# One AdaLN block on eight cores: combine weights from tanh, and the tail of each half in more and shorter steps

## The chip, the cores and the metric

The kernel runs on the 8 cores of one Trainium2 chip, one batch row of 512 tokens per core, without any exchange between the cores. Each core has TensorE (PE), VectorE (DVE), ScalarE (ACT), GpSimd (POOL), SyncE (SP, which here only issues DMAs) and its DMA queues. Each engine takes its instructions strictly in the order of the program; engines are coupled by semaphores alone. The metric is the device time of the slowest core in microseconds, as the median of several executions.

## The reference

One transformer block with adaptive layer norms. x has shape (8, 512, 128), f32 throughout.

```python
mod = (silu(c) @ wmod).reshape(8, 6, 1, -1)
h = layernorm(x) * (1 + ca) + sa
x = x + ga * delta_rule_attention(h)        # 16 heads of 8, gated recurrence over 512 tokens
h = layernorm(x) * (1 + cb) + sb
x = x + gb * ffn(h)

def ffn(X):                                 # D_MODEL 128, 16 heads, 8 experts, TOP_K 2, D_FF 256
    X = X + softmax_attention(rmsnorm(X, norm1_w)) @ wo
    h2 = rmsnorm(X, norm2_w)
    probs = softmax(h2 @ router_w)
    topw, topi = top_k(probs, 2)
    topw = softmax(topw)                    # a softmax over the two best probabilities
    combine = sum(one_hot(topi, 8) * topw[..., None], axis=1)
    shared = swiglu(h2, sh_gate, sh_up, sh_down)
    spec = einsum('etd,te->td', every_expert(h2), combine)
    return X + shared + spec
```

All eight experts are computed for every token; `combine` (512 x 8, two entries other than zero per token) weighs them.

## The kernel before

The program has two parts. The first, up to about 119 us, is the recurrence and is not touched. The second is softmax attention and the experts, and its order on every engine comes from one list `order`, built before any instruction is issued. Each engine runs through that list in a loop of its own (`for kind, a, b in order`) and issues only the kinds that it has work for. So moving one entry moves the work of several engines at once.

*Attention windows.* The 512 tokens are two halves of 256 query tokens; per half there are 8 pairs of heads, so 16 turns. `attention_window(w)` lists four places i = 0 to 3 (`NU` = 4). Each place ends with a score tile of turn w: TensorE multiplies (L1494), VectorE takes the row maximum (`row_maximum`, L1135). At place 2, before that tile, stand for turn w-1: `split` (GpSimd L676 to L679, the four maxima in three bfloat16 parts), `maxima` (a TensorE transposition, copied by ScalarE, L836), the remainder of an expert weight on GpSimd (`weights_low`, L693) and `beside` (GpSimd L687, writes the maxima beside q). Turn w-2 gets its shifted scores (L1519) and exponentials (L843), turn w-3 its value products (L1534). Windows 16 and 17 only drain.

*The tail of a half.* When a half's attention is done, it needs the output projection, the residual, an RMS norm (`rms` on ScalarE, `rms_root` on GpSimd, `rms_scale` on VectorE), a transposition (`h2_rows`), a split into high and low parts (`h2_rest`), the router logits, and then a chain of 22 small VectorE instructions on 128 x 16 or 128 x 2 numbers that gives the combine weights. `combine_rows` transposes them on TensorE, `combine_out` copies them, and SyncE writes 8 KB to DRAM and reads it back spread over all partitions, 8 transfers of 128 KB (L549). The table `TAIL` gives for each entry two numbers. For half 0 it is a slot: slot s stands in window 11 + s // 4 at place s % 4, ahead of that place's other work. Slots from 28 on come after the windows. For half 1 it is the step of the experts.

*Experts.* `expert_steps` counts u. In step u, TensorE computes gate and up product u (18 per half: the shared expert and 8 routed ones, in two pieces), ScalarE its silu (L881), VectorE the product with up (L1237); then come the half 1 entries of `TAIL` with step u. VectorE then weighs product u-1 with the combine weights (`weigh`, L1244), and ScalarE and GpSimd split piece u-2 into a high and a low part (L892, L698). `LAG` steps later follows the down product, which accumulates in PSUM. Gate product u needs VectorE's product u-4, since there are four PSUM banks (`NGU`). A half's weighing waits for its spread weights. `FIRST_WEIGHED` sets from which step on up to two pieces of a half are weighed per step.

PSUM banks 0 to 2 form a ring that scores, maxima and all tail products share; `take` waits for the release of the unit three places earlier.

## Time and profile before

| | us |
|---|---|
| median of 3 runs | 241.4 |
| lowest, highest | 240.45, 241.65 |
| the profiled execution's own time | 239.71 |
| its span on the slowest core (3) | 238.0 |
| spans of the other cores | 234.8 to 237.8 |
| TensorE busy, share of the span | 195.8, 82% |
| VectorE busy | 170.6, 72% |
| GpSimd busy | 139.1, 58% |
| ScalarE busy | 109.7, 46% |

Durations are read from one profiled execution on the slowest core. Its own time is 1.7 us below the median, and 1.7 us above its span. Busy shares are means over stages with different limits, so they tell little of a change that touches the last third; that stretch is read from the timelines of the engines, where the bracket behind a row gives the idle time before it and who ended it. Matmul ends are modelled.

### The profile page before, as it was taken

What the parts mean: (1) busy time and instruction counts of PE and PEld (TensorE: products, weight loads), DVE (VectorE), ACT (ScalarE), POOL (GpSimd) and SP (SyncE); (2) the same over time, 40 slices, a digit from 0 to 9 for tenths busy, and PEclk for the clock granted to TensorE, in tenths of its full rate; (3) what the DMA queues carried; (4) which work ended last, traced back from release to release, by engine and by line L of the source; (5) the groups of instructions that cost most, each with busy time, mean ns of one, the idle gap of its engine ahead of it and who ended that gap; (6) DMA issues with size and microseconds to landing.
All of it is one profiled execution on the core that took longest, in us unless ns stands there. A gap on an engine that the chain in (4) does not pass through costs nothing.

```text
span 238.0 us, 3761 instructions; the slowest of 8 cores (234.8 to 238.0 us)
## 1 busy us (share of the span) xinstructions
PE 195.8 (82%) x1269; PEld 126.9 (53%) x1269; DVE 170.6 (72%) x373; ACT 109.7 (46%) x216; POOL 139.1 (58%) x224
## 2 busy tenths in 40 slices
PE   7796159999999786978788888898888849599993
PEld 7545013434589685924223333343336849499992
DVE  3565899999699863053876787787885576977990
ACT  2227210100211036152647878788689467465760
POOL 2160599595799991030037757758585364466992
PEclk9889555999999997597997999999999988979997
DMA  5200000000000000220590122211220600005001
GB/s 120 82 0 0 1 0 3 0 1 0 0 0 3 0 0 0 53 83 13 163 155 9 60 66 69 66 34 44 61 67 9 172 0 0 0 17 165 3 0 44
DMA packets 9826, 9.32 MB, mean 39 GB/s; under 512 B 1312, under 2 KB 8240, under 8 KB 9808
## 3 DMA queue, kind: packets, MB, share of 16 engines
q1 hardware_dynamic: 9520, 8.69, 13.7%
q10 hardware_dynamic: 288, 0.39, 0.9%
q8 instruction: 10, 0.16, 0.3%
q14 instruction: 8, 0.07, 0.1%
HBM read 7.82 MB, written 1.26 MB: 38 GB/s over the span
## 4 chain that ended last, share of the span: by engine, by line
DVE 40%; PE 34%; POOL 8%; issue 6%; DMA 5%; ACT 5%; DVEq 0%; POOLq 0%; ACTq 0%; SPq 0%
DVE negm L1135 10%; POOL act_lo L698 6%; DVE sh L1057 4%; DVE sprod L1055 4%; PE psum L1353 3%; PE psum L1494 3%; DMA wmod_sb<-wmod 3%; PE psum L1313 3%; PE psum L1534 2%; DMA cb_first<-combine_rows 2%; DVE tb L1038 2%; DVE lm L1029 2%; PE psum L1563 2%; DVE tmp L1028 2%; ACT tb L786 2%
## 5 line engine op out<-in xcount | busy, mean ns | idle before, releaser
L1135 DVE TENSOR_REDUCE negm<-psum 128x1 f32<-128x512 f32 x64 | 40.9, 685 | 11.3 <-PE psum L1494 9.9
L698 POOL TENSOR_TENSOR act_lo<-hid,act_hi 128x256 fp32r<-128x256 f32 x36 | 28.6, 817 | 16.4 <-ACT act_hi L892 16.4
L843 ACT ACTIVATE ex<-psum 128x1024 f32<-128x1024 f32 x32 | 31.8, 1020 | 4.2 <-PE psum L1519 4.0
L1534 PE MATMUL psum<-ex,v_ext 128*32 128x256 f32 x256 | 21.3, 406 | 2.6 <-ACT ex L843 2.5
L1494 PE MATMUL psum<-ks,qs 64*128 64x512 bf16 x64 | 22.6, 394 | 0.7 <-DVE ks L1126 0.4
L1563 PE MATMUL psum<-h_hi,w_hi 128*128 128x256 f32 x72 | 21.7, 301 | 0.4 <-DVE hid L1237 0.4
L1237 DVE TENSOR_TENSOR hid<-psum,ex 128x256 f32<-128x256 f32 x36 | 14.9, 417 | 8.6 <-ACT ex L881 8.3
L1564 PE MATMUL psum<-h_hi,w_lo 128*128 128x256 f32 x72 | 21.0, 292 | 0.0
L1565 PE MATMUL psum<-h_lo,w_hi 128*128 128x256 f32 x72 | 21.0, 292 | 0.0
L892 ACT ACTIVATE act_hi<-hid 128x256 fp32r<-128x256 f32 x36 | 15.0, 416 | 13.1 <-DVE hid L1244 10.8
L1346 PE MATMUL psum<-amp,ident 128*128 128x512 f32 x16 | 11.6, 880 | 9.5 <-POOL amp L624 9.5
L676 POOL CAST mpad<-negm 128x4 bf16<-128x4 f32 x16 | 3.2, 201 | 25.7 <-DVE negm L1135 25.7
L693 POOL TENSOR_TENSOR w_lo<-w_raw,w_hi 128x384 fp32r<-128x384 f32 x18 | 17.9, 996 | 0.5 <-ACT w_hi L858 0.5
L652 POOL TENSOR_TENSOR amp<-py,sh 128x1024 f32<-128x1024 f32 x7 | 17.6, 2542 | 0.2 <-ACT py L772 0.2
L1519 PE MATMUL psum<-qs,ks 64*128 64x256 bf16 x128 | 16.9, 279 | 0.4 <-POOL qs L687 0.4
L1353 PE MATMUL psum<-tb,ident 128*128 128x512 f32 x32 | 15.1, 602 | 0.2 <-DVE tb L1038 0.2
L1563 PEld LDWEIGHTS psum<-h_hi,w_hi 128*128 128x128 f32 x72 | 14.5, 201 | 1.2 <-DVE hid L1237 0.6
L881 ACT ACTIVATE ex<-psum 128x256 f32<-128x256 f32 x36 | 13.4, 373 | 3.4 <-PE psum L1565 3.4
L1564 PEld LDWEIGHTS psum<-h_hi,w_lo 128*128 128x128 f32 x72 | 14.5, 201 | 0.0
L1565 PEld LDWEIGHTS psum<-h_lo,w_hi 128*128 128x128 f32 x72 | 14.4, 201 | 0.0
L1390 PE MATMUL psum<-amp,ident 128*128 128x128 f32 x112 | 13.7, 278 | 0.9 <-POOL amp L652 0.9
L1390 PEld LDWEIGHTS psum<-amp,ident 128*128 128x128 f32 x112 | 12.9, 192 | 1.6 <-POOL amp L652 1.6
(258 smaller groups left out, 458.8 us busy)
## 6 DMA issues: line engine op xcount, KB each, us to landing
w_raw<-w_experts SPq DMA_DIRECT2D x9, 384.0 KB, 3.4
cb_first<-combine_rows SPq DMA_DIRECT2D x8, 128.0 KB, 3.6
ex<-combine_rows SPq DMA_DIRECT2D x8, 128.0 KB, 3.2
score_rows<-parts SPq DMA_DIRECT2D x2, 240.0 KB, 2.6
qs<-score_rows SPq DMA_DIRECT2D x2, 240.0 KB, 4.7
ks<-score_rows SPq DMA_DIRECT2D x2, 240.0 KB, 6.3
wmod_sb<-wmod ACTq DMA_DIRECT2D x1, 384.0 KB, 6.2
score_rows<-parts SPq DMA_DIRECT2D x2, 160.0 KB, 2.1
```

The source lines that it names most:

```text
L652: pool.tensor_tensor(oprod[:, n % NO], py[:, n, :, DH:R].rearrange("p i k -> p k i").unsqueeze(3).broadcast_to([P, DH, C, R]), sh[:, n].re ...
L693: pool.tensor_tensor(w_lo[:, e, piece], w_raw[:, e % 2, piece], w_hi[:, e, piece], ALU.subtract).then_inc(s_wlo, 1)
L698: pool.tensor_tensor(act_lo[:, u % NA, :], hid[:, u % NH, :], act_hi[:, u % NA, :], ALU.subtract).then_inc(s_alo, 1)
L843: act.activation(ex[:, n % NX], psum[:, 3 + 2 * (n % 2):5 + 2 * (n % 2), :], ACT.Exp, scale=SCALE).then_inc(s_ex, 1)
L1135: dve.tensor_reduce(negm[:, w % 2, i // 2, i % 2:i % 2 + 1], ring_bank(u), AX, ALU.max, negate=True).then_inc(s_rel_dve, 1)
L1353: last = pe.matmul(bank(f), ident[:, :], tb[:, f, i].rearrange("p n k r -> p (n k r)"), start=False, stop=(i == C - 1), skip_group_check=True)
L1390: last = pe.matmul(dst, ident[:, :], oprod[:, n % NO, k], start=False, stop=(k == DH - 1), skip_group_check=True)
L1494: pe.matmul(dst, qs[head(g), p, tt * P:(tt + 1) * P], ks[head(g), p, :], start=True, stop=True, tile_position=(64 * g, 0)).then_inc(s_ring, 1)
L1534: last = pe.matmul(bank(7)[at:at + 32, 0:HT], v_ext[:, 2 * j + i, 2 * p + g, :], ex[:, n % NX, g, half_of(i)], start=first, stop=final, ti ...
L1563: pe.matmul(dst, w_hi[:, e, columns], rhs_hi, start=start, stop=False, skip_group_check=True)
L1564: pe.matmul(dst, w_lo[:, e, columns], rhs_hi, start=False, stop=False, skip_group_check=True)
L1565: return pe.matmul(dst, w_hi[:, e, columns], rhs_lo, start=False, stop=stop, skip_group_check=True)
```

## The change

For a half's combine weights the kernel before used the exponentials of logits less the best one, their sum, a second exponential of the difference between the two best probabilities, and its share. The changed one uses ScalarE's tanh in both places: exp(x) as (1 + t) / (1 - t) with t = tanh(x / 2), on 18 numbers (16 logits and the two second-best ones), and the two shares as a half plus and minus half a tanh. The e-to-the-power step on GpSimd (half 1) and its constant go. The steps of VectorE's chain are cut into nine entries where there were seven, and `TAIL` gives other slots to nearly all entries. `LAG` goes from 10 to 9 and `FIRST_WEIGHED` from (3, 5) to (2, 5).

```diff
-    LAG = 10
+    LAG = 9
-    FIRST_WEIGHED = (3, 5)
+    FIRST_WEIGHED = (2, 5)
...
-        TAIL = (("context_rows", 1, 3), ("output_projection", 6, 4), ("residual", 6, 4), ("rms", 7, 6),
...
+        TAIL = (("context_rows", 1, 4), ("output_projection", 3, 5), ("residual", 4, 5), ("rms", 5, 6),
...
-                elif kind == "difference_exp" and a == 1:
-                    pool.wait_ge(s_dd, 2)
-                    pool.tensor_tensor(r1[:, 5, :], e_base[:, 0:TPH], r1[:, 4, :], ALU.pow).then_inc(s_de, 1)
...
-                elif kind == "logits_exp":
+                elif kind == "logits_tanh":
                     act.wait_ge(s_lgm, a + 1)
-                    act.activation(rt[:, 1], rt[:, 0], ACT.Exp).then_inc(s_lge, 1)
-                elif kind == "difference_exp" and a == 0:
-                    act.wait_ge(s_dd, 1)
-                    act.activation(r1[:, 5, :], r1[:, 4, :], ACT.Exp).then_inc(s_de, 1)
+                    act.activation(th[:, 0], lg_less[:, :], ACT.Tanh, scale=0.5).then_inc(s_lge, 1)
+                elif kind == "difference_tanh":
+                    act.wait_ge(s_dd, a + 1)
+                    act.activation(r1[:, 5, :], r1[:, 4, :], ACT.Tanh, scale=0.5).then_inc(s_de, 1)
...
+            def second_logit():
+                link(dve.scalar_tensor_tensor(rt[:, 3], rt[:, 2], -3e38, less, ALU.mult, ALU.add))
+                link(dve.tensor_reduce(second, rt[:, 3], AX, ALU.max))
                 dve.sem_inc(s_lgm, 1)
...
+            def halves():
+                link(dve.tensor_tensor(rt[:, 0], rt[:, 2], rt[:, 4], ALU.add))
+                link(dve.tensor_tensor(rt[:, 1], rt[:, 4], rt[:, 2], ALU.subtract))
+                link(dve.tensor_scalar(rt[:, 0], rt[:, 0], 0.5, None, ALU.mult))
+
+            def exponents(h):
                 dve.wait_ge(s_lge, h + 1)
-                link(dve.tensor_reduce(r1[:, 2, :], rt[:, 1], AX, ALU.add))
+                link(dve.tensor_scalar(th[:, 1], th[:, 0], -1.0, 1.0, ALU.mult, ALU.add))
+                link(dve.reciprocal(th[:, 1], th[:, 1]))
+                link(dve.scalar_tensor_tensor(th[:, 2], th[:, 0], 1.0, th[:, 1], ALU.add, ALU.mult))
+
+            def difference():
+                link(dve.tensor_reduce(r1[:, 2, :], th[:, 2, 0:TPH * E].rearrange("p (t e) -> p t e", e=E), AX, ALU.add))
                 link(dve.reciprocal(r1[:, 2, :], r1[:, 2, :]))
...
+                link(dve.scalar_tensor_tensor(r1[:, 4, :], th[:, 2, TPH * E:], 1.0, r1[:, 2, :], ALU.subtract, ALU.mult))
                 dve.sem_inc(s_dd, 1)
...
+            def combine(h):
                 dve.wait_ge(s_de, h + 1)
-                link(dve.tensor_scalar(r1[:, 6, :], r1[:, 5, :], 1.0, None, ALU.add))
-                link(dve.reciprocal(r1[:, 6, :], r1[:, 6, :]))
-                link(dve.tensor_tensor(r1[:, 7, :], r1[:, 5, :], r1[:, 6, :], ALU.mult))
...
+                link(dve.scalar_tensor_tensor(rt[:, 1], rt[:, 1], 0.5, wide(5), ALU.mult, ALU.mult))
+                link(dve.tensor_tensor(comb[:, :, :], rt[:, 0], rt[:, 1], ALU.add))
                 dve.sem_inc(s_cm, 1)
```

The slots, before and after (half 0 / half 1): projection 6/4 and 3/5, residual 6/4 and 4/5, rms 7/6 and 5/6, rms_scale 9/7 and 9/8, h2_rows 13/8 and 10/10, h2_rest 14/10 and 12/10, logits 15/10 and 12/11, best_logit 15/11 and 13/11, find_first 17/11 and 14/12, find_second 20/11 and 16/13 (its two last instructions now second_place, 17/13, its two first now second_logit, 15/13), halves 18/13 and exponents 19/13 (new), difference 22/12 and 20/13, block_residual 24/24 and 21/24, shares and combine 24/13 and 25/14, now one combine 23/14, combine_rows 29/17 and 24/17, combine_out 30/17 and 25/17.

What it makes of the order on the engines is shown at three places. First VectorE in attention window 15. `negm` are the row maxima, `rt` and `r` the small tiles of the router chain. Before:

```order
L1135 TENSOR_REDUCE negm<-psum 128x1 x3
L1193 SCALAR_TENSOR_TENSOR rt<-rt 128x16
L1194 TENSOR_REDUCE r<-rt 128x2
L1195 TENSOR_TENSOR rt<-rt,r 128x16
L1196 TENSOR_TENSOR rt<-rt,rank 128x16
L1184 TENSOR_REDUCE r<-rt 128x2
L1185 TENSOR_TENSOR rt<-rt,r 128x16
L1202 TENSOR_REDUCE r<-rt 128x2
L1203 RECIPROCAL r<-r 128x2
L1204 TENSOR_TENSOR rt<-rt 128x16
L1205 TENSOR_REDUCE r<-rt 128x2
L1206 SCALAR_TENSOR_TENSOR r<-r 128x2
```

and now (`lg_less` are the logits less the best one, with the second-best behind them, `th` the tanh values):

```order
L1133 TENSOR_REDUCE negm<-psum 128x1
L1172 TENSOR_REDUCE r<-rt 128x2
L1173 TENSOR_TENSOR rt<-rt,r 128x16
L1133 TENSOR_REDUCE negm<-psum 128x1
L1197 TENSOR_TENSOR rt<-rt 128x16
L1198 TENSOR_TENSOR rt<-rt 128x16
L1199 TENSOR_SCALAR rt<-rt 128x16
L1133 TENSOR_REDUCE negm<-psum 128x1
L1204 TENSOR_SCALAR th<-th 128x18
L1205 RECIPROCAL th<-th 128x18
L1206 SCALAR_TENSOR_TENSOR th<-th 128x18
L1133 TENSOR_REDUCE negm<-psum 128x1
```

Before, the window's last three row maxima stood together and the search for the second expert and the difference came behind them. Now eight small instructions stand between the window's four maxima, and find_second's two just ahead of the first.

Second ScalarE in the experts of half 0, from the squares of half 1's RMS norm (`t,sums`) to its transposed rows (`h2T`); `ex<-psum` is a silu, `act_hi` a high part. Before:

```order
L868 ACTIVATE t,sums<-x 128x128 x2
L892 ACTIVATE act_hi<-hid 128x256
L881 ACTIVATE ex<-psum 128x256
L892 ACTIVATE act_hi<-hid 128x256
L881 ACTIVATE ex<-psum 128x256
L874 ACTIVATE h2T<-psum,norm_w 128x256
L876 ACTIVATE h_hi<-h2T 128x256
```

and now:

```order
L866 ACTIVATE t,sums<-x 128x128 x2
L890 ACTIVATE act_hi<-hid 128x256
L879 ACTIVATE ex<-psum 128x256
L890 ACTIVATE act_hi<-hid 128x256
L879 ACTIVATE ex<-psum 128x256
L890 ACTIVATE act_hi<-hid 128x256
L879 ACTIVATE ex<-psum 128x256
L890 ACTIVATE act_hi<-hid 128x256
L879 ACTIVATE ex<-psum 128x256
L872 ACTIVATE h2T<-psum,norm_w 128x256
L874 ACTIVATE h_hi<-h2T 128x256
```

Two silus stood between the squares and h2T; now there are four.

Third VectorE a few steps later, half 1's router chain between weighings (`hid<-hid,cb_first`) and products (`hid<-psum,ex`). Before:

```order
L1188 SCALAR_TENSOR_TENSOR rt<-rt,rank 128x16
L1184 TENSOR_REDUCE r<-rt 128x2
L1185 TENSOR_TENSOR rt<-rt,r 128x16
L1193 SCALAR_TENSOR_TENSOR rt<-rt 128x16
L1194 TENSOR_REDUCE r<-rt 128x2
L1195 TENSOR_TENSOR rt<-rt,r 128x16
L1196 TENSOR_TENSOR rt<-rt,rank 128x16
L1184 TENSOR_REDUCE r<-rt 128x2
L1185 TENSOR_TENSOR rt<-rt,r 128x16
L1244 TENSOR_TENSOR hid<-hid,cb_first 128x256
L1237 TENSOR_TENSOR hid<-psum,ex 128x256
```

and now:

```order
L1184 SCALAR_TENSOR_TENSOR rt<-lg_less,rank 128x16
L1172 TENSOR_REDUCE r<-rt 128x2
L1173 TENSOR_TENSOR rt<-rt,r 128x16
L1243 TENSOR_TENSOR hid<-hid,cb_first 128x256
L1236 TENSOR_TENSOR hid<-psum,ex 128x256
L1188 SCALAR_TENSOR_TENSOR rt<-rt,lg_less 128x16
L1189 TENSOR_REDUCE lg_less<-rt 128x2
L1193 TENSOR_TENSOR rt<-rt,lg_less 128x16
L1194 TENSOR_TENSOR rt<-rt,rank 128x16
L1172 TENSOR_REDUCE r<-rt 128x2
L1173 TENSOR_TENSOR rt<-rt,r 128x16
```

Nine small instructions in a row became three, a pair of weighing and product, and then a longer row, of which the first six are shown.

## Rows read from the trace of the kernel before

**Rows 1.** Spans of all cores.
```profile
core 3: 238.0 us, clock 0.901
```

**Rows 2.** GpSimd timeline: start, duration (us), engine, line, operation [idle before].
```profile
167.57 0.20 POOL L676 CAST mpad<-negm 128x4 bf16<-128x4 f32 x1 [1.51 <-DVE negm L1135]
...
171.72 0.20 POOL L676 CAST mpad<-negm 128x4 bf16<-128x4 f32 x1 [1.24 <-DVE negm L1135]
...
174.89 0.20 POOL L676 CAST mpad<-negm 128x4 bf16<-128x4 f32 x1 [0.54 <-DVE negm L1135]
...
175.88 0.99 POOL L693 TENSOR_TENSOR w_lo<-w_raw,w_hi 128x384 fp32r<-128x384 f32 x1
...
177.49 0.73 POOL L717 TENSOR_TENSOR t<-x,rows 128x256 f32<-128x256 f32 x1
```

**Rows 3.** VectorE timeline, windows 15 and 16 of attention.
```profile
172.16 0.17 DVE L1188 SCALAR_TENSOR_TENSOR rt<-rt,rank 128x16 f32<-128x16 f32 x1
...
172.80 2.02 DVE L1135 TENSOR_REDUCE negm<-psum 128x1 f32<-128x512 f32 x3
...
176.39 0.52 DVE L1204 TENSOR_TENSOR rt<-rt 128x16 f32<-128x16 f32 x1
...
177.14 0.40 DVE L1206 SCALAR_TENSOR_TENSOR r<-r 128x2 f32<-128x2 f32 x1
...
178.46 0.58 DVE L1211 TENSOR_SCALAR r<-r 128x2 f32<-128x2 f32 x1 [0.25 <-DVE ctx L1145]
...
179.28 0.71 DVE L1213 TENSOR_TENSOR r<-r 128x2 f32<-128x2 f32 x1
```

**Rows 4.** ScalarE timeline, end of attention.
```profile
177.75 1.92 ACT L843 ACTIVATE ex<-psum 128x1024 f32<-128x1024 f32 x2
...
181.33 1.28 ACT L848 ACT_TABLE_LOAD   x1
```

**Rows 5.** Chain that ended last, the first spread.
```profile
183.32 4.70 DMA cb_first<-combine_rows
```

**Rows 6.** VectorE timeline, first half of the experts.
```profile
185.57 0.42 DVE L1237 TENSOR_TENSOR hid<-psum,ex 128x256 f32<-128x256 f32 x1 [0.36 <-ACT ex L881]
188.05 0.43 DVE L1244 TENSOR_TENSOR hid<-hid,cb_first 128x256 f32<-128x256 f32 x1 [2.05 <-DMA cb_first<-combine_rows]
...
192.44 1.42 DVE L1162 TENSOR_SCALAR xr<-x,rstd_f 128x128 f32<-128x128 f32 x2
...
195.96 0.42 DVE L1237 TENSOR_TENSOR hid<-psum,ex 128x256 f32<-128x256 f32 x1 [1.10 <-ACT ex L881]
...
197.24 0.42 DVE L1237 TENSOR_TENSOR hid<-psum,ex 128x256 f32<-128x256 f32 x1 [0.52 <-ACT ex L881]
...
199.30 0.42 DVE L1237 TENSOR_TENSOR hid<-psum,ex 128x256 f32<-128x256 f32 x1 [0.97 <-ACT ex L881]
```

**Rows 7.** TensorE timeline, three transpositions of the tail.
```profile
180.73 0.28 PE L1626 MATMUL psum<-ident,comb 128*16 128x128 f32 x1 [0.37 <-DVEq L1219]
...
193.91 0.44 PE L1551 MATMUL psum<-ident,xr 128*128 128x128 f32 x2 [3.99 <-DVE xr L1162]
...
208.35 0.38 PE L1626 MATMUL psum<-ident,comb 128*16 128x128 f32 x1 [2.12 <-DVEq L1219]
```

**Rows 8.** Stretches: busy us (xinstructions) of PE, PEld, DVE, ACT, POOL; granted clock; DMA.
```profile
195.00:196.00 1.00, 1.00 (x7) 1.00 (x6) 0.04 (x1) 1.00 (x4) 0.30 (x1) 0.50 0.00 0
...
209.00:210.00 1.00, 1.00 (x6) 1.00 (x6) 0.91 (x4) 1.00 (x4) 0.67 (x1) 0.50 0.06 16
...
213.00:221.00 8.00, 8.00 (x71) 8.00 (x69) 5.56 (x12) 4.78 (x14) 5.38 (x8) 1.00 0.47 132
```

**Rows 9.** GpSimd timeline, end of the experts.
```profile
217.15 1.89 POOL L698 TENSOR_TENSOR act_lo<-hid,act_hi 128x256 fp32r<-128x256 f32 x2 [2.29 <-ACT act_hi L892]
...
220.76 12.71 POOL L698 TENSOR_TENSOR act_lo<-hid,act_hi 128x256 fp32r<-128x256 f32 x15
```

**Rows 10.** ScalarE timeline, a table load inside the experts.
```profile
199.28 1.28 ACT L915 ACT_TABLE_LOAD   x1
```

More of the change, by code:

```diff
@@ L93, in adaln_block @@
         minus_half = sb("minus_half", [P, NT])
-        e_base = sb("e_base", [P, NT])
         st6 = sb("st6", [P, NT, 6])
@@ L1268, in _ @@
                     find_first()
+                elif kind == "second_logit":
+                    second_logit()
                 elif kind == "find_second":
                     find_second()
+                elif kind == "second_place":
+                    first_of(rt[:, 4])
+                elif kind == "halves":
+                    halves()
+                elif kind == "exponents":
+                    exponents(a)
                 elif kind == "difference":
-                    difference(a)
-                elif kind == "shares":
-                    shares(a)
+                    difference()
                 elif kind == "combine":
-                    combine()
+                    combine(a)
                 elif kind == "combine_out":
```

44 lines of the change are left out of this document (17 added, 27 removed).

## The prediction

> **What bounds the kernel now.** I started with the spans of all cores: the profiled core is the slowest, 238.0 us [rows 1]; its execution took 239.71 us, so 1.7 us lie around the span. The page's chain gives the shares (VectorE 40%, TensorE 34%), but the change touches only what comes after about 163 us, so the rest was read from there, engine by engine, in the timeline.
>
> Attention windows 11 to 15 first. GpSimd's first instruction on a window's maxima (L676) starts once the window's last row maximum on VectorE is done. It marks the pace: 167.57, 171.72 and 174.89 [rows 2], so window 14 took 4.15 us and window 15 3.17 us. Four row maxima are 2.6 us of that. The three last ones of window 15 run without a gap behind the three instructions of find_first [rows 3]: some 0.6 us of small VectorE work per window fits under the round trip through GpSimd and TensorE (which the third score tile waits for), if it stands before that tile. Whatever stands ahead of the fourth tile is paid in full.
>
> Then the start of the experts. From 174.89 the chain goes over GpSimd, TensorE and ScalarE (two exponentials from 177.75, table load for the silus at 181.33) [rows 4]. The combine weights go beside it: VectorE's small chain, a transposition, the write of 8 KB, and then the spread to all partitions, of which the first piece takes 4.70 us in the chain [rows 5]. VectorE has its fourth product at 185.57, finished by 185.99, and then stands 2.05 us until the spread weights are in: the first weighing starts at 188.05 [rows 6]. That wait is the first thing which ends last.
>
> Third, the queue behind it. TensorE stands 3.99 us before the transposition of xr (half 1's h2_rows), because the residual and all after it were queued behind that weighing [rows 7]. It then runs at a granted clock of 0.50, that is, at 1.2 GHz [rows 8], and VectorE waits 1.10, 0.52 and 0.97 us for its products, 2.6 us in all [rows 6]. From 199.3 on VectorE has no gap, and TensorE waits 2.12 us for it before the combine transposition of half 1 at 208.35, with another fall of the clock to 0.50 behind it [rows 7, 8].
>
> Last, the end. GpSimd takes up the expert remainders of half 1 at 217.15 and has 17 of them and the block residual without a pause until 233.5 (the last 15 alone 12.71 us) [rows 9]. Nothing in the change shortens that stretch, so everything hangs on when it starts, which is step 23 of the experts on TensorE, about 8 us after 208.35.
>
> **The change part by part.**
>
> *The arithmetic.* VectorE's small instructions per half stay 22: before 2+3+6+5+3+3, after 2+3+2+2+2+3+3+3+2. They cost 0.2 us from start to start, as before [rows 3]. The number gives nothing; the places do.
>
> *Two table loads* of ScalarE go (1.28 us each, 199.28 the first [rows 10]), since the order of the new program has none there. They sit where VectorE has no gap, so I cost them at nothing on the path. The same holds for the power that GpSimd took over from ScalarE.
>
> *FIRST_WEIGHED (3, 5) to (2, 5)* changes nothing. In expert_steps the limit is a minimum over 2+2*late and u; at step 3 it is 3 either way, at step 4 it is 4, and so on. The list of steps comes out identical. LAG 10 to 9 brings each down product one step forward. Its input is ready by then in every step before the end, and the end is GpSimd's: nothing.
>
> *Half 0's tail in the windows.* The projection moves from slot 6 to 3, the residual from 6 to 4; this takes 0.5 us from window 12 and puts it into window 11. h2_rows at slot 10 must wait on TensorE for xr ahead of window 13's maxima: +0.4 (0 to 0.4). Window 14 now holds the rest, the best logit, find_first and second_logit: about 0.45+0.4+0.6 less 0.6 hidden, and 0.4 in full, 1.3 over the bare 3.17 against 0.98 before: +0.3. Window 15 held find_first alone, hidden; now it holds find_second, second_place and halves (7 instructions, 1.4 us, 0.6 hidden) and exponents (3, 0.6 us in full): +1.4 bare. Twelve instructions that stood behind the last maximum are now ahead of it, so this is the cost side of the change.
>
> The bare 0.2 us is not safe here. At 176.39 a product of two SBUF tiles took 0.52 us instead of 0.17 and ended with GpSimd's remainder w_lo that had begun at 175.88; three more took 0.40, 0.58 and 0.71 [rows 2, 3]. In window 15 GpSimd now also runs the block residual (moved from slot 24 to 21, two instructions of 0.73 [rows 2]), so halves can be stopped up to three times: the upper end for the window is +2.4. I take 1.9. Sum for the last maximum: 0.4+0.3+1.9 = +2.6 us, ends 1.6 and 3.4.
>
> The Trainium skill says in "SBUF — State Buffer", section "Who interferes with whom", that a VectorE instruction with two SBUF inputs and a GpSimd instruction that reads SBUF exclude each other for a whole instruction, while a reduction never contends. By that rule the upper end of window 15 holds and the total below would be -1.5 instead of -2.0 us. By the rows, instructions of this kind also ran in 0.17 us while GpSimd was between instructions, which is why I stay in the middle.
>
> *From the last maximum to the experts.* The combine instructions are now ready early, but the transposition stands on TensorE ahead of the last value products and scores. If the combine is stopped twice (w_lo, then qs), TensorE waits until about 2.9 us after the mark. ScalarE in turn loses the stop before 177.75 that waited for the difference. I count -0.3 to +0.25, and take 0. The fourth product then ends at 185.99+2.6 = 188.6.
>
> *The wait for the spread weights.* The transposition comes 2.9 to 3.1 us after the mark at 177.5, so at about 180.5 instead of 180.73 [rows 7]; from there to the first weighing it was 7.3 us, so the spread lands near 187.8. The product at 188.6 is later: the wait is gone. First weighing 188.6 against 188.05: +0.5 (ends -0.7 and +1.6). So what the windows lose is first paid with the 2.05 us of the wait.
>
> *Half 1's tail.* The gain is here. The residual is no longer queued behind a stopped weighing, and h2_rows stands after the tenth gate product instead of the eighth. From the first weighing on (0.8 us per step of one product and one weighing, 0.4 us for each) VectorE reaches rms_scale after some 4.8 us, with xr ready at 5.7; TensorE has finished its tenth step at 4.0: it stands 1.8 us instead of 3.99. If the clock falls all the same, products 11 and 12 come 1.2 us late and VectorE keeps that much of its 2.6 us of waiting; about 0.4 of the 1.42 us that rms_scale took beside GpSimd [rows 6] comes back: -1.8. If the clock stays, all 2.6 and 0.9 of rms_scale come back: -3.5. I take -2.5, ends -1.5 and -3.5. Behind that the combine of half 1 is VectorE's as before. TensorE will stand longer there, some 4 instead of 2.12 us, and the clock falls as it did. From there to the end: 0.
>
> **Sum:** +2.6 + 0 - 2.1 - 2.5 = -2.0 us on the execution of 239.71 us, 237.7 us. The median of the three runs is 241.4; scaled by the same ratio (0.9917) that is 239.4 us.
>
> **Rivals.**
> A, slower: the lock between VectorE and GpSimd in windows 14 and 15. Nine of the instructions moved ahead of the last maximum read two SBUF tiles or are plain scalings; the four stopped ones ran over by 0.35, 0.23, 0.41 and 0.54, 0.38 on average [rows 3]. If all nine are stopped: 2.1 bare + 3.4 = 5.5 us. The first weighing comes 3.4 us late, and with the -1.8 of a fallen clock the total is +1.6: 243.0 us. It decides from a delay of the last maximum above 4.6 us (2.1+2.5). For it: GpSimd is busy for most of window 15. Against: reductions and row maxima, which fill most of the time, run beside GpSimd at full speed.
> B, the gain is larger: TensorE's wait at h2_rows is too short for the clock to fall, and the windows lose only the bare counts: -0.7 - 3.5 = -4.2, 237.2 us. For it: 1.8 us is less than either wait before a fall. Against: 2.12 us was enough.
> C, no change: the windows cost 3.4 us and half 1 gives 1.5: +1.6 - 1.5, 241.4 us, or up to 1 us on either side. For it: TensorE needs about 1.0 us per step from step 9 on (nine matmuls, 71 of them in 8 us [rows 8]), more than VectorE's 0.8, so the gaps of VectorE may return in another place.
>
> **How the numbers follow.** The forecast 0.47, A 0.16, B 0.13, C 0.24. A difference under 0.5% (1.2 us) can hardly be told from none here. So faster 0.60, same 0.24, slower 0.16. The forecast's own range is 238.2 to 240.2. The whole range reaches to B's value and over C to the near side of A: 237.0 to 242.0.
>
> **What would show it.** (1) The maxima split of window 15 starts 1.6 to 3.4 us later than 174.89. (2) No wait for cb_first before the first weighing, which lies within 187.3 to 189.6. (3) TensorE's wait before the transposition of xr is near 1.8 us instead of 3.99, and the waits of VectorE behind it sum to under 1.5 us. (4) No table load after the one before the silus. (5) The combine transposition of half 1 at about 206.4, and from there to the end 29.6 us as before. The forecast is wrong if the windows cost over 4.6 us, or if VectorE waits as long as before between the first weighing and half 1's combine.

## The result, and the profile after

The changed kernel takes 243.17 us (median of 20 runs, 241.75 to 244.07) where the kernel before, beside it on the same chip, takes 240.87 (20 runs, 240.1 to 243.42). Some runs show a slower state, with a lower clock on one die or both; the medians are of all runs, and each ratio and each comparison in the table further down uses the fast runs alone. The ratio is 1.0084, 95% interval 1.0061 to 1.0107: slower, by about 2 us. Forecast was 0.8% faster.

The profiled execution took 243.77 us. Its slowest core, 5, had a fall of TensorE's clock at 168 to 175 us which no other core had, so another core's span stands beside its own:

```profile
core 0: 239.3 us, clock 0.903
...
core 5: 242.1 us, clock 0.876
```

The readings use the same marks as the prediction. The *mark* of a window is the start of GpSimd's first instruction on its maxima (L676 before, L677 after). The *first weighing* is VectorE's first product with `cb_first`; the *combine transposition* is TensorE's L1626 before, L1631 after. Worked out from the timelines of every core, in us:

| mean over the 8 cores | before | after | difference | forecast |
|---|---|---|---|---|
| start of the span to the mark of window 10 | 155.3 | 155.7 | +0.4 | 0 |
| windows 11 to 14 | 15.1 | 16.9 | +1.9 | +0.7 |
| window 15 | 3.17 | 6.28 | +3.1 | +1.9 |
| last mark to first weighing | 12.7 | 12.4 | -0.3 | -2.1 |
| first weighing to combine transposition | 20.4 | 17.75 | -2.65 | -2.5 |
| from there to the end | 29.75 | 30.1 | +0.3 | 0 |

Without the fall on core 5, windows 11 to 14 are +1.73 on every core. The gain in half 1 is there; half 0's windows cost nearly twice what was forecast, and the stretch behind them did not give back the wait that vanished.

The -2.1 of the forecast is the wait of the profiled core (2.05 us [rows 6]). On the other cores of the kernel before it differs widely, here cores 4 and 7, and its mean over the eight is 1.6 us:

```profile
188.30 0.42 DVE L1244 TENSOR_TENSOR hid<-hid,cb_first 128x256 f32<-128x256 f32 x1 [2.88 <-DMA cb_first<-combine_rows]
```
```profile
185.05 0.42 DVE L1244 TENSOR_TENSOR hid<-hid,cb_first 128x256 f32<-128x256 f32 x1 [0.47 <-DMA cb_first<-combine_rows]
```

What does not vary is the end of the fourth product, 11.1 us behind the last mark on every core. Without the wait, the forecast's first weighing stands there: 11.1 us behind the mark (188.6 less 177.5), which is -1.6 from the mean of 12.7.

VectorE after, core 5, window 15 and the start of the experts:

```profile
176.96 0.95 DVE L1173 TENSOR_TENSOR rt<-rt,r 128x16 f32<-128x16 f32 x1
177.94 0.69 DVE L1133 TENSOR_REDUCE negm<-psum 128x1 f32<-128x512 f32 x1
178.55 0.69 DVE L1197 TENSOR_TENSOR rt<-rt 128x16 f32<-128x16 f32 x1
179.28 0.17 DVE L1198 TENSOR_TENSOR rt<-rt 128x16 f32<-128x16 f32 x1
179.48 0.59 DVE L1199 TENSOR_SCALAR rt<-rt 128x16 f32<-128x16 f32 x1
...
191.88 0.78 DVE L1236 TENSOR_TENSOR hid<-psum,ex 128x256 f32<-128x256 f32 x2 [5.49 <-ACT ex L879]
...
194.46 0.41 DVE L1243 TENSOR_TENSOR hid<-hid,cb_first 128x256 f32<-128x256 f32 x1
```

GpSimd after, core 5, the same stretch and the end:

```profile
175.90 0.20 POOL L677 CAST mpad<-negm 128x4 bf16<-128x4 f32 x1 [1.36 <-DVE negm L1133]
...
176.88 0.99 POOL L694 TENSOR_TENSOR w_lo<-w_raw,w_hi 128x384 fp32r<-128x384 f32 x1
177.86 0.67 POOL L688 TENSOR_TENSOR qs<-mrows,qs 128x256 bf16<-128x256 bf16 x1
178.48 0.73 POOL L715 TENSOR_TENSOR t<-x,rows 128x256 f32<-128x256 f32 x1
179.29 0.76 POOL L716 TENSOR_TENSOR x_tok<-x_tok,t 128x256 f32<-128x256 f32 x1
182.19 0.20 POOL L677 CAST mpad<-negm 128x4 bf16<-128x4 f32 x1 [2.15 <-DVE negm L1133]
...
224.83 12.71 POOL L699 TENSOR_TENSOR act_lo<-hid,act_hi 128x256 fp32r<-128x256 f32 x15
```

The three long small instructions of VectorE end with a GpSimd instruction beside them: L1173 at 177.91 with w_lo (177.87), L1197 at 179.24 with t (179.21), L1199 at 180.07 with x_tok (180.05). They take 0.95, 0.69 and 0.59 us; L1198, which begins at 179.28, just ahead of x_tok at 179.29, takes 0.17. The row maximum at 177.94 ran beside qs and took its usual 0.69. The three overruns are 1.72 us, all of them ahead of the last row maximum; before, window 15 had none [rows 3]. GpSimd's last group (12.71 us for 15 instructions) is as it was [rows 9].

TensorE after, core 5, behind the last mark and at the two transpositions of half 1:

```profile
183.37 0.37 PE L1505 MATMUL psum<-ident_bf,mpad 128*128 128x128 bf16 x2 [2.84 <-POOL mpad L680]
...
185.45 1.08 PE L1539 MATMUL psum<-ex,v_ext 128*32 128x256 f32 x8
...
200.37 0.44 PE L1556 MATMUL psum<-ident,xr 128*128 128x128 f32 x2 [0.65 <-DVE xr L1160]
...
212.21 0.28 PE L1631 MATMUL psum<-ident,comb 128*16 128x128 f32 x1 [2.77 <-DVEq L1218]
```

The same engine on core 0, which stands for the seven cores without the early fall:

```profile
173.41 0.27 PE L1505 MATMUL psum<-ident_bf,mpad 128*128 128x128 bf16 x2 [1.36 <-POOL mpad L680]
...
175.01 0.39 PE L1499 MATMUL psum<-ks,qs 64*128 64x512 bf16 x1 [0.79 <-DVE negm L1133]
...
179.69 0.37 PE L1505 MATMUL psum<-ident_bf,mpad 128*128 128x128 bf16 x2 [2.25 <-POOL mpad L680]
```

Stretches of core 0 (columns as in [rows 8]):

```profile
172.00:176.00 4.00, 1.85 (x22) 0.69 (x20) 3.80 (x10) 2.58 (x4) 3.47 (x8) 1.00 0.12 20
...
176.00:186.00 10.00, 7.75 (x56) 2.40 (x54) 3.82 (x14) 5.47 (x8) 4.46 (x9) 0.50 0.09 33
```

And of the kernel before, core 3:

```profile
172.00:176.00 4.00, 3.20 (x36) 1.02 (x36) 3.65 (x14) 3.73 (x6) 3.09 (x10) 1.00 0.30 83
...
176.00:186.00 10.00, 8.59 (x84) 5.67 (x85) 6.10 (x20) 7.97 (x17) 6.60 (x8) 1.00 0.10 29
```

This is the second loss. While VectorE works through the added steps of windows 14 and 15, TensorE runs out of work: on core 0 it is busy for 1.85 of the 4 us from 172 (3.20 before), with stops of 1.36 and 0.79. At 176 its clock falls to 0.50, that is 1.2 GHz, and stays there for 10 us; the stop of 2.25 ahead of the last maxima falls into that time. The fall begins between 174 and 177 us on seven cores and lasts 10 us on each; on core 5, which had one at 168 already, it begins at 182 and lasts 7. The kernel before has no fall in this stretch on any core. Eight value products take 1.08 us instead of 0.64 (core 3 of the kernel before):

```profile
177.19 0.64 PE L1534 MATMUL psum<-ex,v_ext 128*32 128x256 f32 x8
```

 The exponentials wait for TensorE, the one at 187.11 of core 5 for 1.76 us:

```profile
182.68 0.20 ACT L916 ACTIVATE r<-r 128x2 f32<-128x2 f32 x1 [1.65 <-DVEq L1212]
...
187.11 1.02 ACT L841 ACTIVATE ex<-psum 128x1024 f32<-128x1024 f32 x1 [1.76 <-PE psum L1524]
...
189.80 1.28 ACT L846 ACT_TABLE_LOAD   x1
```

(ScalarE after, core 5; the last row is the only table load left behind the attention.)

### The profile page after: what moved, and what is told of

The parts are those of the page before. It is cut to its first block, busy times and chain, and to the rows that moved or that the text cites. A ratio compares the mean times of both kernels' runs of the same rounds, so it can differ in the third digit from the quotient of the medians.

```text
span 242.1 us, 3761 instructions; the slowest of 8 cores (237.5 to 242.1 us)
## 1 busy us (share of the span) xinstructions
PE 199.7 (82%) x1269; PEld 127.3 (53%) x1269; DVE 170.6 (70%) x373; ACT 108.0 (45%) x215; POOL 139.3 (58%) x222
## 4 chain that ended last, share of the span: by engine, by line
DVE 40%; PE 37%; POOL 8%; ACT 5%; issue 5%; DMA 3%; DVEq 0%; POOLq 0%; ACTq 0%
DVE negm L1133 11%; POOL act_lo L699 6%; DVE sh L1055 4%; PE psum L1539 4%; DVE sprod L1053 4%; PE psum L1358 3%; PE psum L1499 3%; PE psum L1318 3%; DMA wmod_sb<-wmod 3%; PE psum L1568 2%; DVE tb L1036 2%; DVE lm L1027 2%; PE psum L1570 2%; PE psum L1569 2%; PE psum L1524 2%
## 5 line engine op out<-in xcount | busy, mean ns | idle before, releaser
L1133 DVE TENSOR_REDUCE negm<-psum 128x1 f32<-128x512 f32 x64 | 41.4, 686 | 13.5 <-PE psum L1499 11.4
L699 POOL TENSOR_TENSOR act_lo<-hid,act_hi 128x256 fp32r<-128x256 f32 x36 | 29.1, 836 | 14.0 <-ACT act_hi L890 14.0
L841 ACT ACTIVATE ex<-psum 128x1024 f32<-128x1024 f32 x32 | 32.4, 1022 | 10.6 <-PE psum L1524 10.4
L1499 PE MATMUL psum<-ks,qs 64*128 64x512 bf16 x64 | 23.5, 412 | 1.7 <-DVE negm L1133 0.8
L1539 PE MATMUL psum<-ex,v_ext 128*32 128x256 f32 x256 | 23.8, 448 | 0.9 <-ACT ex L841 0.9
L1568 PE MATMUL psum<-h_hi,w_hi 128*128 128x256 f32 x72 | 21.1, 293 | 0.0
L694 POOL TENSOR_TENSOR w_lo<-w_raw,w_hi 128x384 fp32r<-128x384 f32 x18 | 17.9, 996 | 3.1 <-ACT w_hi L856 3.1
L1351 PE MATMUL psum<-amp,ident 128*128 128x512 f32 x16 | 11.6, 882 | 9.5 <-POOL amp L625 9.5
L677 POOL CAST mpad<-negm 128x4 bf16<-128x4 f32 x16 | 3.3, 209 | 27.8 <-DVE negm L1133 27.8
L1524 PE MATMUL psum<-qs,ks 64*128 64x256 bf16 x128 | 18.9, 299 | 0.4 <-POOL qs L688 0.4
L1358 PE MATMUL psum<-tb,ident 128*128 128x512 f32 x32 | 15.1, 602 | 0.2 <-DVE tb L1036 0.2
L879 ACT ACTIVATE ex<-psum 128x256 f32<-128x256 f32 x36 | 13.4, 373 | 3.1 <-PE psum L1570 3.1
L1569 PEld LDWEIGHTS psum<-h_hi,w_lo 128*128 128x128 f32 x72 | 14.0, 195 | 0.0
L1395 PEld LDWEIGHTS psum<-amp,ident 128*128 128x128 f32 x112 | 12.9, 192 | 1.6 <-POOL amp L653 1.6
```

The lines of the kernel that those rows point to most:

```text
L694: pool.tensor_tensor(w_lo[:, e, piece], w_raw[:, e % 2, piece], w_hi[:, e, piece], ALU.subtract).then_inc(s_wlo, 1)
L699: pool.tensor_tensor(act_lo[:, u % NA, :], hid[:, u % NH, :], act_hi[:, u % NA, :], ALU.subtract).then_inc(s_alo, 1)
L841: act.activation(ex[:, n % NX], psum[:, 3 + 2 * (n % 2):5 + 2 * (n % 2), :], ACT.Exp, scale=SCALE).then_inc(s_ex, 1)
L1133: dve.tensor_reduce(negm[:, w % 2, i // 2, i % 2:i % 2 + 1], ring_bank(u), AX, ALU.max, negate=True).then_inc(s_rel_dve, 1)
L1358: last = pe.matmul(bank(f), ident[:, :], tb[:, f, i].rearrange("p n k r -> p (n k r)"), start=False, stop=(i == C - 1), skip_group_check=True)
L1395: last = pe.matmul(dst, ident[:, :], oprod[:, n % NO, k], start=False, stop=(k == DH - 1), skip_group_check=True)
```

## The experiments

Theory behind the first runs: the loss is the lock between VectorE and GpSimd in window 15 (1.7 us) plus TensorE's stops with its fallen clock (2 us). First rival: the whole cost is where half 0's steps stand. Second rival: tanh itself. All runs in one table, from the timelines of all cores (us, means over the cores, window 15 the median). The third column of times runs from the first weighing to the combine transposition of half 1, the fourth from there to the end; "of the kernel before" means with its numbers in `TAIL`:

| run | window 15 | last mark to first weighing | to combine transposition | to the end | ratio to before (95%) |
|---|---|---|---|---|---|
| the kernel before | 3.17 | 12.7 | 20.4 | 29.75 | 1 |
| the changed kernel | 6.28 | 12.4 | 17.75 | 30.1 | 1.0084 (1.0061 to 1.0107) |
| half 1 only | 3.17 | 15.7 | 17.7 | 29.6 | 0.9986 (0.9940 to 1.0032) |
| half 0 only | 6.28 | 12.4 | 19.9 | 30.6 | 2 runs: 246.8 against 241.5 us |
| behind the last maximum | 3.17 | 16.1 | 17.75 | 29.75 | 1.0024 (0.9978 to 1.0069) |
| one operand | 4.95 | 12.2 | 17.8 | 29.95 | 0.9956 (0.9914 to 0.9997) |
| kept busy | 6.26 | 10.6 | 17.7 | 29.6 | 2 runs: 241.1 against 242.2 us |
| tanh only | 3.17 | 15.7 | 20.9 | 29.8 | 1.0075 (1.0032 to 1.0119) |
| half 1's new order, exponentials | 3.17 | 13.0 | 19.1 | 29.7 | 0.9916 (0.9881 to 0.9952) |
| the same, late residual | 3.17 | 11.4 | 19.1 | 30.0 | 0.9848 (0.9787 to 0.9908) |
| that one again | 3.17 | 11.9 | 19.1 | 29.7 | 0.9898 (0.9857 to 0.9939) |
| changed, late residual | 5.34 | 12.9 | 17.8 | 29.25 | 1.0003 (0.9969 to 1.0038) |
| changed, all three repairs | 4.55 | 10.5 | 17.8 | 29.3 | 0.9894 (0.9803 to 0.9985) |
| late residual, LAG 9 | 3.17 | 12.0 | 19.2 | 29.7 | 0.9883 (0.9793 to 0.9973) |
| changed, LAG 10 | 6.28 | 12.4 | 17.9 | 29.7 | 1.0056 (1.0014 to 1.0098) |
| tanh in half 1 only, late residual | 3.17 | 11.6 | 17.5 | 29.4 | 0.9792 (0.9737 to 0.9847) |

**Half 1 only** (changed kernel, half 0 at the slots of the kernel before):

```diff
-("output_projection", 3, 5), ... ("second_place", 17, 13), ("halves", 18, 13), ... ("combine", 23, 14)
+("output_projection", 6, 5), ... ("second_place", 20, 13), ("halves", 22, 13), ... ("combine", 25, 14)
```

> Changed kernel with the tail of half 0 back in the slots of the kernel before (its new steps at slots 20 to 25); half 1's slots, tanh and LAG 9 stay. Theory: the loss is all in the attention windows, and half 1's new order is worth 2.5 us, so 240.9 - 2.5 = 238.4 us, ratio to before 0.990. The last maximum lies as in before; the wait for the spread weights (about 2 us) is there again. Rival: what half 1 gains from the first weighing on is only time that had been lost before it (the spread is late or not), so with half 0 restored nothing remains: ratio 0.998 to 1.002.

The windows are back at 3.17 and half 1 keeps its 17.7, yet the kernel is no faster than before, where 0.990 was expected: 3.0 us appear between the last mark and the first weighing. ScalarE and TensorE of core 4 show the place:

```profile
179.52 0.20 ACT L916 ACTIVATE r<-r 128x2 f32<-128x2 f32 x1 [3.33 <-DVEq L1212]
```
```profile
180.69 1.08 PE L1539 MATMUL psum<-ex,v_ext 128*32 128x256 f32 x8 [3.11 <-ACT ex L841]
```

The tanh chain does more ahead of ScalarE's second function (15 small instructions where the exponentials have 11, and more of them are stopped by GpSimd). The exponentials of the attention are queued behind that function, and TensorE behind those; its clock falls within that stop. Neither theory had this: with tanh, half 0's steps cost 3 us in their old places too.

**Half 0 only** (changed kernel, half 1 at the steps of the kernel before).

> Changed kernel with half 1's entries back at the steps of the kernel before (new ones at steps 11 and 12); half 0's new slots stay. Theory: the windows cost 4.8 us up to the last maximum and 1.8 us of slow clock behind it, of which the vanished wait of 2.1 us pays back a part: 240.9 + 4.5 = 245.4 us, ratio 1.019. Rival (half 1's order gives nothing by itself): 243.2 us, ratio 1.009, as the changed kernel.

Window 15 and the stretch behind it are those of the changed kernel, and of half 1's gain only 0.5 us is left: 19.9. Stage by stage the changed kernel is half 0's stages from this run and half 1's from the one before. The totals do not add in the same way, since half 0 with tanh in its old places costs 3 us of its own.

**Behind the last maximum** (as half 1 only, but the combine in one piece at slot 24, its transposition at 25).

> Half 1 as in the changed kernel; half 0's slots of before up to find_first, then the whole chain behind the last row maximum: second_logit, find_second, second_place at slot 20, halves, exponents, difference at 21, tanh of the difference and combine at 24, transposition 25, copy 26, block residual 26. Theory: the windows cost nothing, and the spread starts 1 to 2 us earlier than in before, since ScalarE's tanh of the difference no longer stands ahead of an exponential and the transposition comes at slot 25 instead of 29: 240.9 - 2.5 - 1.0 = 237.4 us, ratio 0.985 (0.980 to 0.990). Rival: the first weighing is bound by ScalarE's exponentials and table load, not by the spread, so this is the same as the kernel with half 1's order only (0.990).

```profile
182.92 0.38 PE L1631 MATMUL psum<-ident,comb 128*16 128x128 f32 x1 [3.59 <-DVEq L1218]
```

TensorE now stops for the chain at the transposition (core 3), and the clock falls all the same; the expected 0.985 was missed. None of the three arrangements tried for this chain in half 0 is free: ahead of the last maximum it costs window time, in the two behind it TensorE waits.

**One operand** (changed kernel; in half 0 the comparison in `second_place` and the three steps of `halves` become reductions of one operand, as here):

```diff
-link(dve.tensor_tensor(rt[:, 0], rt[:, 2], rt[:, 4], ALU.add))
+link(dve.tensor_reduce(rt[:, 0], rt[:, 2].unsqueeze(3), AX, ALU.max))
```

> Changed kernel, but for half 0 the comparison in second_place and the three instructions of halves are replaced by four reductions of the same size (a reduction over an axis of length one as a copy), which read one SBUF operand. Number, place and order of VectorE's instructions stay; half 0's combine weights are other numbers than the reference's. Theory of the lock: the three stretched instructions in window 15 (0.95, 0.69 and 0.59 us) take 0.17 us each, window 15 takes 4.6 instead of 6.3 us, total 241.5 us, ratio to before 1.003; less if the clock then does not fall either (239.7). Rival: the length of the window comes from the count of instructions and the waits of the chain, the stretched ones merely fill a wait that is there anyway: window 15 stays over 6.0 us, total 243.2 us, ratio 1.009.

Half 0's combine weights are then not the reference's, so this is a measurement and no kernel to use. With just as many instructions, window 15 is shorter by 1.33 us. The reductions ran beside GpSimd's w_lo, qs and t (175.74 to 178.07 on core 6) without a stop:

```profile
176.63 0.16 DVE L1282 TENSOR_REDUCE rt<-rt 128x16 f32<-128x16 f32 x1
...
177.02 0.17 DVE L1284 TENSOR_REDUCE rt<-rt 128x16 f32<-128x16 f32 x1
...
178.44 0.48 DVE L1206 SCALAR_TENSOR_TENSOR th<-th 128x18 f32<-128x18 f32 x1
```

The stop moved to L1206 (0.48 instead of 0.18) and L1204 (0.27 instead of 0.16), together 0.4 us. The lock is shown, and it is no matter of chance. From 160 us on, in all sixteen traces of this case, each of the 717 small products, sums and scalings of SBUF tiles that began with more than 0.2 us left of a GpSimd instruction longer than 0.5 us was stopped; none of the 354 reductions and none of the 128 reciprocals of 128x2 that began so was.

The clock fell on every core of this execution, but for a shorter time on three, which shows its price. Core 2, then core 0 (columns as above):

```profile
180.00:183.00 3.00, 3.00 (x28) 0.57 (x26) 0.53 (x2) 1.70 (x3) 0.90 (x1) 0.50 0.01 3
183.00:189.00 6.00, 6.00 (x56) 5.04 (x57) 2.24 (x8) 5.25 (x13) 3.08 (x4) 1.00 0.69 167
```
```profile
176.00:184.00 8.00, 6.84 (x53) 2.28 (x51) 2.55 (x10) 4.85 (x8) 3.79 (x9) 0.50 0.10 38
```

On cores 2, 3 and 5, where the fall lasted 3 to 4 us, the first weighing came 11.3 us behind the mark; on cores 0, 1 and 7, where it lasted 10 us, 12.6 to 12.7.

**Kept busy** (changed kernel; 2 idle matmuls of 256 columns before the maxima of window 14, 4 before those of window 15, into the bank that they will fill).

> Changed kernel with idle matmuls of 256 columns into the ring bank of the maxima, two before the maxima of turn 14 and four before those of turn 15, while TensorE waits for GpSimd. Theory of the clock: TensorE stays at 2.4 GHz from 176 to 186 us, the stretch from the last maximum to the first weighing falls from 12.4 to about 10.6 us, ratio to before 1.002. Rival: the stretch is bound by ScalarE (exponentials and table load), the low clock costs nothing there: 1.009 as the changed kernel, or more by the added matmuls.

Core 0, columns as above:

```profile
176.00:186.00 10.00, 8.90 (x88) 6.09 (x89) 3.03 (x12) 8.31 (x17) 5.87 (x10) 1.00 0.20 53
```

Window 15 stays at 6.26, the clock stays at 2.4 GHz, and the first weighing comes 10.6 us behind the mark, on most cores 10.3, instead of 12.4. The fallen clock cost 1.8 to 2.1 us. With it up, the fourth product ends 10.35 us behind the mark, 0.8 us earlier than the forecast's 11.1.

**Tanh only** (the changed kernel's arithmetic at the places of the kernel before, LAG 10).

> Tanh arithmetic alone: both halves' entries in the slots of the kernel before, new ones beside the old, LAG 10. Theory: half 0's chain behind the last maximum has 17 small instructions and three of its stretched ones stand ahead of ScalarE's second tanh, which stops an exponential for 3.3 us instead of 0.9; TensorE idles, the clock falls, and the first weighing comes 2.5 to 3 us later than in before; half 1 gains at most 0.4 us: ratio 1.011. Rival: the tanh is as fast as the exponentials, and without the table loads a bit faster: 0.998 to 1.000.

0.75% slower: the same stop of 3.33 us of ScalarE as in half 1 only, the same fall of the clock. In these places tanh is a loss, and half 1 gains nothing from it either: 20.9 us against 20.4, without its two table loads.

**Half 1's new order with exponentials** (kernel before with the second numbers of the changed `TAIL`, `shares` at 14), and **the same with half 0's block residual at slot 28 instead of 24**, each on its own:

> Kernel before with its exponentials, LAG 10 and half 0's slots, and only half 1's entries at the new steps (projection 5, rms_scale 8, h2_rows 10, logits 11, find_first 12, find_second 13). Theory: the 2.5 us that the stretch from the first weighing to half 1's combine transposition gave up in the changed kernel come from these steps alone; the last maximum and the first weighing lie as in before, ratio 0.990 (0.987 to 0.993). Rival: part of them came from the two table loads and the power that are gone from half 1; then this keeps 1.3 us or more of the 2.5, ratio 0.995 to 1.000.

> As the kernel before with half 1's new steps, and half 0's block residual at slot 28 instead of 24. Theory of the lock: the four stretched instructions of half 0's chain behind the last maximum (0.52, 0.40, 0.58, 0.71 us) lose two, the combine of half 0 comes 0.9 us earlier, and so do the spread and the first weighing, since that waits for the spread: ratio 0.986. Rival: the chain waits for ScalarE's exponential anyway and the first weighing is not moved: 0.990.

Both are faster than either kernel. The order alone takes half 1 from 20.4 to 19.1 us, which tanh is not needed for. The residual in its old place stopped the combine chain of half 0 twice (0.58 and 0.71 us for 0.17 [rows 3]); moved, GpSimd has it at 181.23 of core 6, the chain takes 0.17 us a step, and the spread weights are in earlier:

```profile
177.29 0.17 DVE L1210 TENSOR_SCALAR r<-r 128x2 f32<-128x2 f32 x1 [0.25 <-DVE ctx L1144]
177.50 0.17 DVE L1211 RECIPROCAL r<-r 128x2 f32<-128x2 f32 x1
177.70 0.16 DVE L1212 TENSOR_TENSOR r<-r 128x2 f32<-128x2 f32 x1
...
185.43 0.42 DVE L1243 TENSOR_TENSOR hid<-hid,cb_first 128x256 f32<-128x256 f32 x1 [0.96 <-DMA cb_first<-combine_rows]
```

The wait before the first weighing, 1.6 us in the mean of the kernel before, is 0.96 on this core and 0.6 in the mean. In the second profiled execution of this kernel ("that one again") the mean is 1.15, and single cores of the two have 0.4 to 2.6 us.

**Changed kernel with the late residual, and with all three repairs** (late residual; one operand; kept busy):

> The changed kernel with one number other: half 0's block residual at slot 28 instead of 21, so that none of its two GpSimd instructions of 0.73 us lies in window 15. Theory (the lock costs what GpSimd has running): in the changed kernel the sum and the difference of halves that stood beside the block residual took 0.69 and 0.59 us instead of 0.17, so window 15 goes from 6.28 to about 5.4 us and the last row maximum comes 0.9 us earlier; TensorE still stops for over a microsecond ahead of the experts, so the clock still falls: about 0.9 us under the changed kernel, ratio to the kernel before 1.004. If the shorter stop also keeps the clock up, 2 us more: 0.996. Rival (where the residual stands does not matter, its cost only moves behind the last maximum): window 15 gains, but the first weighing comes no earlier, ratio 1.008.

> The three repairs of the changed kernel at once: half 0's window 15 chain as reductions of one operand (four instructions compute other numbers, so the output is not the reference's), the block residual at slot 28, and six idle matmuls of 256 columns before the maxima splits of windows 14 and 15, which keep TensorE's clock up. Theory (the changed kernel's loss is the lock plus the fallen clock, and both add up with the gain in half 1): 1.3 us of window 15 from the reductions, up to 0.5 more from the residual, 2 us from the clock: about 3.5 us under the changed kernel, 239.4 us where the kernel before has 240.9, ratio 0.993 to 0.995. Rival (the three overlap, since a shorter stop of TensorE already spares the clock): no faster than the run with reductions alone, 0.996 or more.

Late residual: window 15 is 5.34, 0.94 us less, which is what L1197 and L1199 had run over (0.52 + 0.42):

```profile
177.53 0.17 DVE L1197 TENSOR_TENSOR rt<-rt 128x16 f32<-128x16 f32 x1
...
177.94 0.17 DVE L1199 TENSOR_SCALAR rt<-rt 128x16 f32<-128x16 f32 x1
```
```profile
181.41 0.37 PE L1505 MATMUL psum<-ident_bf,mpad 128*128 128x128 bf16 x2 [1.30 <-POOL mpad L680]
```
```profile
179.00:189.00 10.00, 8.70 (x59) 3.63 (x57) 2.61 (x11) 6.72 (x9) 5.37 (x10) 0.50 0.16 50
```

(Core 5 in all three; the middle one TensorE, the last one a stretch with the columns as above.) TensorE now waits 1.30 us instead of 2.84 for the last maxima, but the clock falls just the same, at 178.7, ahead of this stop and behind the two in windows 14 and 15, which are as long as in the changed kernel (1.36 and 0.79). So the long stop is not what the fall hangs on, and the expectation that a shorter one might spare it missed. With all three repairs (here too half 0's weights are not the reference's) window 15 is 4.55, that is 1.38 over the bare 3.17 and what the prediction had counted for ten instructions without a stop (1.4); the clock stays up, the first weighing comes 10.5 us after the mark, and the ratio 0.9894 is 1.9% under the changed kernel. The two causes add up: 1.7 us from window 15 and 1.9 behind it. The end is 0.8 us shorter as well, as with the late residual alone; no run explains that.

**LAG**, tried both ways (late residual with 9, changed kernel with 10), because half 1 took 17.75 us in the runs with LAG 9 and tanh but 19.1 with LAG 10 and exponentials:

> The kernel before (exponentials) with half 1's new steps, half 0's block residual at slot 28 and, new here, LAG 9 instead of 10. Theory (LAG is not free, as the prediction had it: TensorE's stop of 1.9 us before the transposition of xr in the run with LAG 10 can hold one down product, and with LAG 9 it does, so the gate products behind it come earlier): from the first weighing to the combine transposition of half 1 17.8 us instead of 19.0, everything else as in the run with LAG 10, 237.5 us, ratio 0.980. Rival (the prediction's: LAG gives nothing, and the 17.75 us of the changed kernel come from its shorter chain): 19.0 us and 0.985.

> The changed kernel with LAG 10 instead of 9 and nothing else. Theory (LAG 9 is worth about a microsecond in half 1): from the first weighing to the combine transposition 19.0 us instead of 17.75, 244.3 us, ratio 1.013. Rival (LAG gives nothing): 17.75 us and 1.008.

My theory fell, twice: 19.2 us with LAG 9, 17.9 with LAG 10. LAG is worth nothing that these runs can show, as the prediction had it.

**Tanh in half 1 alone**, exponentials in half 0, late residual, beside a second run of the late residual on the same chip. The core of the edit (`combine` and `difference` branch in the same way):

```diff
 elif kind == "logits_tanh":
     act.wait_ge(s_lgm, a + 1)
-    act.activation(th[:, 0], lg_less[:, :], ACT.Tanh, scale=0.5).then_inc(s_lge, 1)
+    if a:
+        act.activation(th[:, 0], lg_less[:, :], ACT.Tanh, scale=0.5).then_inc(s_lge, 1)
+    else:
+        act.activation(rt[:, 1], less, ACT.Exp).then_inc(s_lge, 1)
```

> Half 0 as in the run with the late block residual (exponentials, slots of the kernel before, block residual at 28), half 1 with the changed kernel's tanh chain at its new steps, LAG 9. Theory (the two table loads of 1.28 us inside the experts are what separates 19.1 from 17.75 us in half 1: behind them VectorE stands about 2 us for one silu): no table load after the one before the silus, no wait of VectorE over 1 us behind the first weighing, 17.75 us from the first weighing to the combine transposition, and the last maximum, the first weighing and the end as in the run with the late residual: 1.3 us under that run on the same chip, ratio to the kernel before 0.980. Rival (the loads are covered, and the 17.75 us of the changed kernel come from its shorter way from the difference to the combine weights, or are lost again at the end): 19 us or the same ratio as the run with the late residual, 0.985.

> The run with exponentials, half 1's new steps and half 0's block residual at slot 28 once more, as direct comparison on the same chip: 0.985, between 0.979 and 0.991, and 19.0 us from the first weighing to the combine transposition of half 1.

This holds the missing 1.3 us. With exponentials, VectorE's longest wait in half 1's tail (core 4 of the repeated run), and the two table loads on ScalarE:

```profile
202.23 0.42 DVE L1236 TENSOR_TENSOR hid<-psum,ex 128x256 f32<-128x256 f32 x1 [2.07 <-ACT ex L880]
```
```profile
198.69 1.28 ACT L914 ACT_TABLE_LOAD   x1
200.52 1.28 ACT L880 ACT_TABLE_LOAD   x1
```

and with tanh in half 1 (core 2), where ScalarE has no table load between 184 us and the combine:

```profile
199.77 0.42 DVE L1266 TENSOR_TENSOR hid<-psum,ex 128x256 f32<-128x256 f32 x1 [0.84 <-ACT ex L879]
```

17.5 us against 19.1, and 0.9792 (0.9737 to 0.9847) against 0.9898 (0.9857 to 0.9939): the intervals do not meet, though the first rests on three runs. The edit takes out the table loads and changes the arithmetic together; what speaks for the loads is VectorE's wait for the silu behind them, 2.0 to 2.1 us on every core with exponentials and nowhere over 0.84 with tanh. At 237.98 us beside 241.61 (medians) this is the fastest version, 2.1% under the kernel before and 2.9% under the changed one by their ratios.

## Why the prediction was wrong, point by point

- **The windows: forecast +2.6, measured +4.84 on the cores without the early fall of the clock.** The term that failed. Window 15 took 3.11 more, forecast 1.9. The bare part was right (1.38 measured with the stops taken away, 1.4 counted). The lock was counted at 0.5 and measured at 1.72: three overruns of 0.78, 0.52 and 0.42, where the rows of before [rows 3] gave 0.38 on average. My upper end, 2.4, was too low by 0.7, since it allowed 1.0 us for three stops, all in `halves`, and left out `second_place`, whose stop was the longest. What GpSimd had to run beside the moved steps was in the text (w_lo, qs, the block residual), and in window 15 w_lo, qs, t and x_tok make a sequence of about 3.2 us with hardly a gap; I should have laid the two timelines side by side instead of taking the middle. By the Trainium skill's rule quoted there ("SBUF — State Buffer", section "Who interferes with whom") the stops come whenever both are there; the trace agrees for L1173 and L1197, which have two inputs, and also in that the reductions were not stopped. L1199, with one, was stopped as well. The other windows: 0.58 for window 11 as counted, but window 12 gave back nothing of the 0.5 that left it (3.68 against 3.62), 0.52 and 0.57 in windows 13 and 14 for 0.4 and 0.3. No run separates what these windows lost.
- **From the last maximum to the first weighing: forecast -2.1, measured -0.3.** The wait for the spread weights is gone, as foreseen (no wait at 194.46), but it was worth 1.6 in the mean and not the 2.1 of the profiled core. And "what the windows lose is first paid with the 2.05 us of the wait" looked at VectorE and the DMA alone. Longer windows 14 and 15 starve TensorE; its clock falls for 10 us, and that costs 1.8 to 2.1. Of this 0.8 us comes back, by which the fourth product ends earlier when the clock is up. The prediction weighed falls of the clock only in half 1, where the kernel before has them [rows 8], and took 1.0 for granted here; the fall is a term that its sum lacks.
- **Half 1's tail: forecast -2.5, measured -2.65.** The size was right, and most of its signs: the combine transposition 17.75 us after the first weighing (forecast 17.8), VectorE's waits behind the first weighing 0.77 us in all before the combine. The working was half right, so that the size came out is in part luck. The order gives 1.3; the other 1.3 come with tanh, by the waits from the two table loads, which I had costed at nothing because VectorE has no gap behind them in the kernel before [rows 10]. There VectorE works off eleven small steps in one piece while ScalarE loads (199.64 to 202.58). With the new steps the loads come 8.4 to 8.8 us behind the first weighing instead of 11.2, and the small steps are spread, so that VectorE's next work is a product that waits for the silu behind both loads. TensorE's wait for xr was 0.65 where I had 1.8, the one at the combine transposition 2.77 where I had 4.
- **The end, LAG, FIRST_WEIGHED: forecast 0.** Right for the end (+0.3) and for LAG (two runs). FIRST_WEIGHED leaves the list of steps as it is.
- **Rival A** had the sign, by 3.4 us of lock; it got 0.16, and its threshold of 4.6 us was passed by 0.2. Measured were 1.7 of lock and about 2 of clock, which A did not have, so that its 243.0 us lies close to the measured 243.2 is luck.

So -2.0 + 2.2 (windows) + 1.8 (last mark to first weighing) = +2.0 us, which is what the ratio of 1.0084 gives (the medians differ by 2.3). The 1.8 is 0.5 for the wait that was smaller in the mean, 2.1 for the clock, and 0.8 back.

**What stays open:** why the cores' times between the last mark and the first weighing spread from 11.2 to 13.4 us in two profiled executions of the same kernel (the spread transfer is the likely part; no run separates it), why windows 11 and 12 together cost 0.64 us when half 0's projection and residual moved up, and why the end is 0.8 us shorter in the runs with tanh and the late residual.

## What to carry to other kernels

Before small VectorE steps are moved into a stretch, write GpSimd's timeline of that stretch beside them: each product, sum or scaling of SBUF tiles that comes to lie beside a long GpSimd instruction costs the rest of that instruction, not 0.2 us. When a change lengthens a stage on one engine, ask what TensorE does meanwhile; a stop of one or two microseconds there may be paid twice, by the clock. And take a change of arithmetic and of order apart by half or stage: here tanh was worth 1.6 us in half 1 in its new order, nothing there in the old one, and cost 3 in half 0.

## What was not expected of the hardware

- TensorE's clock fell to 1.2 GHz behind stops of 1.36 and 0.79 us, with 1.85 us of work in 4, and stayed there for 10 us, where the falls of the profiled core before took 3 to 4 (from 194 and from 208 us). With six idle matmuls in these windows it stayed up.
- A scaling with a constant, which reads one tile (L1199), was stopped like the instructions with two: 0.59 us beside x_tok, 0.17 without. Reciprocals of 128x2, which also read one tile, were not (0.17 in all 128 cases).
- ScalarE's two table loads (1.28 us each) cost the path nothing at one place, under a run of small VectorE steps, and at another VectorE waited 2 us for the silu behind them.
